# Two attention layers on one image per core: one table for all eight PSUM banks, a shorter start, new orders

**Profiler page.** The page is one execution under the profiler, slowest core; times in us unless marked ns, Lnnn a source line. Parts: engine busy times, 40 slices in busy tenths (PEclk is TensorE's granted clock), DMA queues, the critical chain, the costliest instruction groups (busy, mean ns, idle before and its releaser), DMA issues.

```text
span 222.2 us, 3487 instructions; the slowest of 8 cores (217.9 to 222.2 us)
## 1 busy us (share of the span) xinstructions
PE 207.4 (93%) x1263; PEld 135.6 (61%) x1263; DVE 171.5 (77%) x281; ACT 111.4 (50%) x205; POOL 133.3 (60%) x81
## 2 busy tenths in 40 slices
PE   8979998899999999999959999999999679999994
PEld 8976655559554364534536474545445358999993
DVE  1681499788999898964999489699965578998663
ACT  2041422553754366776736668478611326756720
POOL 8980457209999989999699999004000003486660
PEclk9979999799999999999996999999999996999999
DMA  4940497931244100000000000000000000001102
GB/s 120 261 149 0 106 217 183 228 83 38 54 102 109 27 3 1 0 3 3 0 3 1 0 1 3 1 2 0 3 0 3 0 0 0 0 4 47 50 25 70
DMA packets 8177, 10.56 MB, mean 48 GB/s; under 512 B 2848, under 2 KB 4896, under 8 KB 8160
## 3 DMA queue, kind: packets, MB, share of 16 engines
q1 hardware_dynamic: 6512, 7.38, 12.5%
q0 software_dynamic: 1072, 2.89, 5.5%
q10 hardware_dynamic: 576, 0.07, 0.2%
HBM read 2.92 MB, written 1.05 MB: 18 GB/s over the span
## 4 chain that ended last, share of the span: by engine, by line
PE 80%; DVE 8%; DMA 5%; ACT 3%; issue 2%; SPq 1%; DVEq 0%; ACTq 0%
PE st L485 16%; PE pv L497 13%; PE work L549 13%; PE pv L508 10%; PE work L643 6%; PE work L601 3%; DMA y<-in_x 3%; PE pv L461 3%; PE work L614 2%; PE work L651 2%; DVE acc L988 2%; PE work L580 2%; PE work L572 2%; PE st L475 2%; DMA qs<-mrow 2%
## 5 line engine op out<-in xcount | busy, mean ns | idle before, releaser
L686 ACT ACTIVATE probs<-st 128x512 f32<-128x512 f32 x144 | 80.2, 597 | 47.3 <-PE st L485 37.5
L838 DVE TENSOR_REDUCE mpart<-work 128x1 f32<-128x512 f32 x128 | 78.7, 678 | 7.0 <-PE work L549 7.0
L789 POOL TENSOR_TENSOR acc<-acc,probs 128x1024 f32<-128x1024 f32 x28 | 67.2, 2428 | 2.1 <-ACT probs L686 0.5
L485 PE MATMUL st<-qs,ks 128*128 128x512 f32 x128 | 53.5, 457 | 2.1 <-DMA qs<-mrow 1.5
L549 PE MATMUL work<-ks,qs 128*128 128x512 f32 x128 | 46.0, 433 | 0.1
L485 PEld LDWEIGHTS st<-qs,ks 128*128 128x128 f32 x128 | 23.0, 192 | 32.6 <-ACT probs L686 27.0
L789 POOL TENSOR_TENSOR acc<-probs 128x1024 f32<-128x1024 f32 x8 | 20.4, 2557 | 23.5 <-ACT probs L686 21.7
L810 POOL TENSOR_TENSOR acc<-probs 128x1024 f32<-128x1024 f32 x4 | 9.5, 2381 | 41.0 <-ACT ks L688 41.0
L497 PE MATMUL pv<-probs,vt 128*32 128x512 f32 x256 | 33.2, 603 | 0.0
L549 PEld LDWEIGHTS work<-ks,qs 128*128 128x128 f32 x128 | 25.0, 200 | 10.2 <-DVE mpart L838 4.9
L988 DVE TENSOR_TENSOR acc<-acc,probs 128x1024 f32<-128x1024 f32 x18 | 24.9, 1411 | 0.8
(11 more groups left out here) (104 smaller groups left out, 248.7 us busy)
## 6 DMA issues: line engine op xcount, KB each, us to landing
y<-in_x SPq DMA_DIRECT2D x4, 256.0 KB, 5.7
qs<-part_hi SPq DMA_DIRECT2D x16, 64.0 KB, 2.0
qs<-part_lo SPq DMA_DIRECT2D x16, 64.0 KB, 2.0
ks<-attn POOLq DMA_DIRECT2D x8, 128.0 KB, 3.8
qs<-attn SPq DMA_DIRECT2D x16, 64.0 KB, 2.0
ks<-part_lo POOLq DMA_DIRECT2D x7, 128.0 KB, 4.1
wqkv<-in_qkv_wT SPq DMA_DIRECT2D x1, 768.0 KB, 9.7
ks<-part_hi POOLq DMA_DIRECT2D x6, 128.0 KB, 4.4
```

What stands on the lines that cost most here:

```text
L485: mm(bank, ks[g][:, j, blk * P:(blk + 1) * P], qs[g][:, c, j, :], start=True, stop=True).then_inc(s_st, 1)
L686: last = nc.scalar.activation(probs[:, n % PRING, part], bank, ACT.Exp)
L789: pool.tensor_tensor(a, first, probs[:, n % PRING, :], ALU.add).then_inc(s_addp, 1)
L838: last = dve.reduce_max(mpart[:, TB * j + tb, half:half + 1], bank, AX.X)
```

**Timings so far.**

| what | before |
|---|---|
| median of 3 runs | 222.49 us (222.4 to 224.24) |
| the profiled execution's own time | 223.97 us |
| its span on the slowest core | 222.2 us |
| PE (TensorE) busy | 207.4 us, 93% |
| DVE (VectorE) busy | 171.5 us, 77% |
| POOL (GpSimd) busy | 133.3 us, 60% |
| ACT (ScalarE) busy | 111.4 us, 50% |
| mean granted TensorE clock, by core | 0.969 to 0.991 |

**Reference program.**

```python
# x: (8, 256, 32, 32), T = 1024 positions
h = group_norm(x, 32 groups) * gn_w + gn_b
qkv = qkv_w @ h + qkv_b                       # 8 heads of 32 channels
w = softmax((q * s).T @ (k * s)), s = 32 ** -0.25
x = x + proj_w @ (v @ w.T) + proj_b           # the first layer
q, k, v = Wq @ x, Wk @ x, Wv @ x              # 32, 32 and 256 channels
x = x + gamma * (v @ softmax(q.T @ k).T)      # the second layer, one head
```

**Change tried.**

- One PSUM tensor of eight banks. The string `banks` names the bank of every entry that takes one, in TensorE's order; `take_bank` waits until the last user of the same bank has been read.
- The query stacks aren't filled any more, and the key stacks only in rows 96 and 97. The score matmuls read 96 rows (`M`) or 98 rows (`S`), where they read 128.
- The root of the variance comes from ScalarE (`Sqrt`), its reciprocal from VectorE, and one Newton step follows instead of three.
- `qkv_w` comes in two loads, queries and keys first, then values. ScalarE scales one half of the first, GpSimd the other.
- The terms of a softmax sum that TensorE adds itself (`ADDER` with a T) are an entry of their own (`ST`), ahead of `SUM`, into the same bank. `SUM` has its own semaphores.
- Warm-up matmuls (`AWAKE`): 17, 10, 3, 10 instead of 17, 13, 6, 18.
- New orders of all engines but GpSimd.

```diff
-NEWTON = 3
+NEWTON = 1
...
-ST_BANKS, WORK_BANKS = 2, 5
+BANKS = 8
...
-AWAKE = (17, 13, 6, 18)
+AWAKE = (17, 10, 3, 10)
...
+    "banks": ("0123456701 2345701234 5761234572 6135047623 1540275603 5104327651 3706425370 1564273016 "
...
-    "tensor": ("F6 X M4 F M3 F M F M3 X M5 S2 M S2 M2 S2 M4 F M S M2 S2 M S M2 S M S M X M S M2 X M4 S M4 S M "
...
+    "tensor": ("F7 M8 F M8 X M S X M2 S M S3 M3 S M2 S M S M2 S M S2 M4 X M S3 F M S M4 S M X S3 M3 S M2 F M2 S "
...
+    "Z": [e for ci in range(len(CHUNKS))
+          for e in [("ST", ci, blk) for blk in range(1, SB) if ADDER[ci][blk] == "T"] + [("SUM", ci)]],
+    "U": [("SPREAD", ci) for ci in range(len(CHUNKS))] +
...
-NO_BANK = ("S", "PV", "PV1", "PVN")
+OWN_SIGNAL = ("S", "PV", "PV1", "PVM", "PVN", "ST", "SUM")
 SCALAR_USES = ("VT", "SPREAD2")
+
+
+def opener(ci):
+
+    return next(e for e in TENSOR_CHAINS["Z"] if e[1] == ci)
+
+
+def takes_bank(e):
+
+    if e[0] in ("PV", "PV1"):
+        return e[2] == 0
+    if e[0] in ("ST", "SUM"):
+        return e == opener(e[1])
+    return e[0] != "PVN"
+
+
+def bank_numbers():
+
+    return [int(d) for d in TURNS["banks"].replace(" ", "")]
...
+    takers = [e for e in tensor_steps if takes_bank(e)]
+    bank_of = dict(zip(takers, bank_numbers(), strict=True))
+    left_by = {e: next((p for p in reversed(takers[:i]) if bank_of[p] == bank_of[e]), None) for i, e in enumerate(takers)}
+    filled = {e: i + 1 for i, e in enumerate(e for e in tensor_steps if e[0] not in OWN_SIGNAL)}
...
-        st = ctx.enter_context(nc.psum_tensor("st", [P, ST_BANKS, HALF], F32))
-        work = ctx.enter_context(nc.psum_tensor("work", [P, WORK_BANKS, HALF], F32))
-        pv = ctx.enter_context(nc.psum_tensor("pv", [P, HALF], F32))
+        psum = ctx.enter_context(nc.psum_tensor("psum", [P, BANKS, HALF], F32))
...
+        def take_bank(e):
+
+            last = left_by[e]
+            if last is None:
+                return
+            if last[0] == "S":
+                nc.tensor.wait_ge(s_exp, HALF_NO[last[1:]] + 1)
+            elif last[0] == "PV":
+                nc.tensor.wait_ge(s_copy0, last[1] + 1)
+            elif last[0] == "PV1":
+                assert last[1] < LAST
+                nc.tensor.wait_ge(s_copy1, last[1] + 1)
+            elif last[0] in ("ST", "SUM"):
+                nc.tensor.wait_ge(s_recip, last[1] + 1)
+            else:
+                wait_used(nc.tensor, last)
...
+            w_v = qkv_wT.rearrange("(k p) o -> p k o", p=P)
+            sp.dma_start(wqkv[:, :, 0:2 * C], w_v[:, :, 0:2 * C]).then_inc(s_wqk, 16)
+            sp.dma_start(wqkv[:, :, 2 * C:3 * C], w_v[:, :, 2 * C:3 * C]).then_inc(s_wv, 16)
...
-                at = HALF_NO[n, half]
-                if at >= ST_BANKS:
-                    pe.wait_ge(s_exp, at - ST_BANKS + 1)
-                bank = st[:, at % ST_BANKS, :]
+                take_bank(("S", n, half))
+                dst = bank(("S", n, half))
...
-                mm(bank, ks[g][:, j, blk * P:(blk + 1) * P], qs[g][:, c, j, :],
+                mm(dst, ks[g][0:ROWS, j, blk * P:(blk + 1) * P], qs[g][0:ROWS, c, j, :],
...
+            def add_to_totals(ci, blk, term):
+
+                opens = blk == min([b for b in range(1, SB) if ADDER[ci][b] == "T"] + [SB])
+                if opens:
+                    pe.wait_ge(s_const, 16 * CONSTS)
+                    take_bank(opener(ci))
+                totals = bank(opener(ci))
+                for q in range(PIECES):
+                    for j in range(GH):
+                        col = (j % 2) * HALF + q * PIECE
+                        last = mm(totals[CH * j:CH * (j + 1), 0:PIECE], pick[:, q, :], term[j // 2][:, col:col + PIECE],
+                                  start=(opens and q == 0), stop=(blk == SB and q == PIECES - 1),
+                                  tile_position=(0, CH * j))
+                return last
+
+            def direct_term(ci, blk):
+
+                wait_exp(pe, unit_no(ci, blk, 1))
+                term = [probs[:, unit_no(ci, blk, pair) % PRING, :] for pair in range(2)]
+                add_to_totals(ci, blk, term).then_inc(s_direct, 1)
+
+            def sum_up(ci):
+
+                for pair in range(2):
+                    wait_add(pe, ci, before(ci, SB), pair)
+                add_to_totals(ci, SB, [acc[:, ci % 2, pair, :] for pair in range(2)]).then_inc(s_sum, 1)
...
-                    last = mm(bank, qs[g][:, c, j, tb * P:(tb + 1) * P], ks[g][:, j, half * HALF:(half + 1) * HALF],
+                    last = mm(dst, qs[g][0:STACK, c, j, tb * P:(tb + 1) * P], ks[g][0:STACK, j, half * HALF:(half + 1) * HALF],
...
-                        pe.wait_ge(s_scaled, 1 + KT)
+                        pe.wait_ge(s_scaled, 2)
+                        pe.wait_ge(s_scaled0, 1)
...
+                    pe.wait_ge(s_wv, 16)
...
+                    nc.scalar.activation(std[:, :], bank(("G2",))[:, 0:KT], ACT.Sqrt).then_inc(s_std, 1)
...
-            act.wait_ge(s_wqkv, 16)
-            for k in range(KT):
-                nc.scalar.mul(wqkv[:, k, 0:2 * C], wqkv[:, k, 0:2 * C], SCALE).then_inc(s_scaled, 1)
+            act.wait_ge(s_wqk, 16)
+            nc.scalar.mul(wqkv[:, 1, 0:2 * C], wqkv[:, 1, 0:2 * C], SCALE).then_inc(s_scaled, 1)
...
-                pool.wait_ge(s_ones, 2 * i + 2)
-                pool.memset(ks[i][STACK:P, :, :].bitcast(F32), 1.0).then_inc(s_ones, 1)
-                pool.wait_ge(s_ones, 2 * i + 3)
-                pool.memset(qs[i][STACK:P, :, :, :].bitcast(F32), 0.0).then_inc(s_ones, 1)
-
+                pool.wait_ge(s_ones, i + 2)
+                pool.memset(ks[i][STACK:ROWS, :, :].bitcast(F32), 1.0).then_inc(s_ones, 1)
+            pool.wait_ge(s_ones, 2 + GROUPS)
+            pool.wait_ge(s_wqk, 16)
+            pool.tensor_scalar(wqkv[:, 0, 0:2 * C], wqkv[:, 0, 0:2 * C], SCALE, None, ALU.mult).then_inc(s_scaled0, 1)
...
-            def affine(bank):
-
-                var = bank[:, 0:KT]
+            def affine(src):
+
+                var = src[:, 0:KT]
+                dve.wait_ge(s_std, 1)
+                dve.reciprocal(rstd[:, :], std[:, :]).then_inc(s_rsqrt, 1)
                 dve.tensor_scalar(half_var[:, :], var, -0.5, None, ALU.mult).then_inc(s_rsqrt, 1)
-                dve.tensor_scalar(rstd[:, :].bitcast(I32), var.bitcast(I32), -0.5, float(0x5F3759DF), ALU.mult,
-                                  ALU.add).then_inc(s_rsqrt, 1)
                 for i in range(NEWTON):
...
+            def invert_sums(ci):
+                wait_summed(dve, ("SUM", ci))
+                if ci > 1:
+                    wait_filled(dve, ("SPREAD", ci - 2))
+                dve.reciprocal(recs[:, ci % 2, :], bank(opener(ci))[:, 0:PIECE]).then_inc(s_recip, 1)
```

More of the change, by code:

```diff
@@ L168 @@
          [("LO", n, half) for n, half in HALVES if n >= L0_UNITS],
-    "R": [e for e in TENSOR_CHAINS["U"] if e[0] != "SPREAD2"] + [("FIN",), ("PVM",)],
+    "R": [(what, ci) for ci in range(len(CHUNKS)) for what in ("SUM", "SPREAD")] +
+         [e for e in TENSOR_CHAINS["U"] if e[0] in ("SUM1", "SPREAD1")] + [("FIN",), ("PVM",)],
 }
@@ L324, in attention @@
         s_copy1 = sem("s_copy1")
+        s_direct = sem("s_direct")
+        s_sum = sem("s_sum")
+        s_recip = sem("s_recip")
         s_addp = sem("s_addp")
@@ L345, in wait_summed, with bank @@
         def wait_summed(eng, e):
-            wait_filled(eng, e)
+            if e[0] == "SUM":
+                eng.wait_ge(s_sum, e[1] + 1)
+            else:
+                wait_filled(eng, e)
+        def bank(e):
+            return psum[:, bank_of[e], :]
+        def take_bank(e):
[11 more added lines that the diff above has]
+                nc.tensor.wait_ge(s_recip, last[1] + 1)
+            else:
+                wait_used(nc.tensor, last)
         def wait_exp(eng, n, halves=2):
@@ L361, in wait_add, with before @@
                 eng.wait_ge(s_addd[ci, pair], 16 * ADDER[ci][:blk + 1].count("D"))
+        def before(ci, blk):
+            return max(b for b in range(blk) if ADDER[ci][b] != "T")
         def wait_added(eng, n):
@@ L366, in wait_added @@
             if ADDER[ci][max(blk, 1)] == "T":
-                wait_summed(eng, ("SUM", ci))
+                eng.wait_ge(s_direct, direct.index((ci, blk)) + 1)
             else:
@@ L474, in scores_by_key @@
                         s0 = (4 * part + 2 * half + q) * P
-                        last = mm(bank[:, q * QUARTER:(q + 1) * QUARTER], ks1[:, s0:s0 + P],
-                                  qs1[:, c * QUARTER:(c + 1) * QUARTER], start=True, stop=True)
+                        last = mm(dst[:, q * QUARTER:(q + 1) * QUARTER], ks1[0:ROWS, s0:s0 + P],
+                                  qs1[0:ROWS, c * QUARTER:(c + 1) * QUARTER], start=True, stop=True)
                     last.then_inc(s_st, 1)
@@ L492, in product_l0 @@
                 if blk == 0:
-                    if ci > 0:
-                        pe.wait_ge(s_copy0, ci)
+                    take_bank(("PV", ci, 0))
```

(65 more changed lines are left out.)

85 lines of the change are left out of this document (39 added, 46 removed), and 24 rows, old and new, of the table TURNS.

**Outcome.** Run time went down by 4.7%.

The changed kernel takes 212.75 us (median of 4 runs, 212.61 to 212.77 for the three undisturbed ones), beside 222.7 us before: a ratio of 0.9534, with a 95% interval of 0.9496 to 0.9573. That is 4.7% faster. The profiled execution took 212.77 us.

What follows compares the result with a forecast made beforehand. It took the start's chain of small steps and TensorE's warm-up to hold the first projection, and reciprocal waits as longest behind it: 222.5 - 3.3 (start) - 2.2 (banks, orders) = 217.0 us, 8 chances in 10 between 211.5 and 221.0.

Steps and rivals of the forecast that it cites:

- The start comes 3.3 us earlier: At the kernel's start: the first projection begins at 15.3 us instead of 18.6, 3.3 us less.
- the first halves of `h`: In the start, written by ScalarE: expected at 15.3 us, where they were there at about 16.3 before.
- The root and Newton term: In the start: two Newton rounds fewer save at least 0.7 us; against that, the square root's 1.28 us table load.
- The warm-up, now 20 records: TensorE's matmuls ahead of the first projection: about 3.2 us instead of 5.89 us, off the path.
- These 3.3 us go through to the end: From first projection to kernel end: the sum takes the start's whole 3.3 us off 222.5 us.
- Banks and orders are worth 2.2 us: Behind the start: freer banks and new orders save waits, estimated at 2.2 us; matmuls, adds and maxima same in number.
- The direct terms, multiplied ahead of the sum, shorten that one wait: At a softmax sum: direct terms multiplied earlier should shorten TensorE's longest wait, 2.6 us for the reciprocals.
- The other side: new waits and a lower clock: Bank waits cost 5 us, half clock in first projections 3 us: 225 us; slower by over 1% given 0.07.
- a term that mostly vanished: The start's term in the sum: first projection earlier, 3.3 us less.
- a term nearly four times too small: The term for waits saved behind the start by freer banks and new orders: 2.2 us less.

**Why the prediction was right, and where it wasn't.**

The main cause of the measured gain, 222.7 to 212.75 us, is one that no single part carries: new orders in which TensorE runs up to six key scores ahead of their exponentials, with a bank table that gives them the room. With the start of before put back, and only the orders and the table kept, the ratio was 0.9476 (0.9419 to 0.9533), no slower than with everything (0.9534). With only the new start kept, it was 0.9899 (0.9843 to 0.9956). With the new orders, but two banks for key scores and six for all else, it was 1.1161 (1.1082 to 1.124): 249.01 us, with TensorE waiting 11.3 us in 25 waits for exponentials. So the orders without the room cost 12%, and with it they give nearly 5%. That it is the running ahead that gains, and not something else in the new orders, is argued from two numbers and not shown by a run of its own: key scores under way (never more than 2 before, more than 2 at 65 of 128 starts after), and the time that the 128 key score matmuls are busy, 53.5 us before, 53.6 with only the new start, 45.0 with only the new orders and the table, 45.2 with everything, and 57 to 58 with the new orders on the divided banks.

**The start comes 3.3 us earlier.** It was 2.6 us on the core whose rows the forecast had used, 2.3 on a core whose clock was up, and 1.95 in the mean of the eight. The forecast put the first halves of `h` (the normalized input) at 15.3 and the projection with them; they came just before 16. `var_eps` (two small columns of the group norm) did fall from 2.33 to 0.17 us, as forecast, but 1.6 us of that lay on the way from the last moments to the second group matmul, and 0.8 us of these went to the input, whose last moments began at 9.60 us in place of 8.79. The root and Newton term was mis-sized. From the end of the second group matmul to the start of `h` it was 2.50 us before (13.01 to 15.51) and 2.85 us after (12.19 to 15.04): two Newton rounds fewer save 1.2 us, at 0.58 each, and the table load of 1.28 us with the root and the reciprocal costs 1.5. So `h` begins only 0.5 us earlier, and 2.1 of the 2.6 us come from the shorter warm-up, behind which TensorE had held the projection back. The warm-up, now 20 records, took 4.11 us and not 3.2, as it ran partly at the lower clock; its end at 16.17 and the projection's start meet.

**These 3.3 us go through to the end.** This is the step that failed. With the old orders the new start gave about 1%, some 2.2 us (ratio 0.9899), and over 4 us between cores of equally high clock (a median of 214.4 beside 219.3 us at 0.988 or more), more than its lead at the first projection; why more, no run shows. Under the new orders it gave no measurable time. On a core at full clock a lead of 2.3 us at the first projection is 0.9 us at the first exponential, 1.7 us at 100 us, and 0.7 us in the span. The forecast missed a second table load: the square root comes with a table of its own, and ScalarE loads the exponential's again, for 1.28 us, right ahead of the first exponential. With the old orders that load ran in idle time. With the new ones it stood in the way, though only some 0.5 us of it stayed. In the Trainium skill, the page ScalarE: Activation LUTs (section Table sets: the hidden batching unit) has `exp` and then `sqrt` as two loads, being in different sets; the trace agrees, with loads at 12.17 and at 39.9 us of 1.28 us each. The larger loss, about 1 us, is an add of VectorE at 130 us that took 3.63 us beside an add of GpSimd, in place of 1.51.

**Banks and orders are worth 2.2 us.** The right thing, and far too small. Divided by the kernel with the new start alone, the whole kernel is at 0.9534 / 0.9899 = 0.963, or some 8 us. The forecast took one row, the wait of 2.64 us for the reciprocals, as the measure of what there was. Another row points much nearer to the gain: weight loads for key scores waiting 27.0 us for exponentials, 57 times at most 0.8 us each. None of those is large, and they hardly show as idle matmuls (0.4 us on core 0): TensorE's idle time fell only from 14.8 to 12.8 us, and the key scores' busy time by 8.3 us. After the change these waits come to 7.3 us, and new ones of 7.0 us stand before query scores. The row doesn't give the size: with the old orders and eight common banks it fell to 11.4 us, and the key scores' busy time only to 51.5.

**The direct terms, multiplied ahead of the sum, shorten that one wait.** They couldn't: the wait was for the first chunk's reciprocals, and only the last chunk has direct terms (its row in `ADDER` alone ends in T). Nor could it be had by itself. With only that wait taken out of the old orders (reciprocals one add earlier, their product seven entries later) the kernel was slower, 227.13 us, ratio 1.0133. TensorE then stood for 2.94 us at a matmul of query scores, since VectorE, busy with adds, had no bank free in time.

**The other side: new waits and a lower clock.** The clock fell less often, not more. On core 0 of before it stood at 1.2 GHz for 3.4 us at about 40, 115 and 183 us; on core 0 after the change not once within its span. What a fall costs can be read between cores of before, which do the same work: on cores 0 and 2 VectorE reaches the reciprocals together at 112.5 us, core 0 falls at 115.0 and is 1.3 us behind from then on, falls at 183.2, and is 2.7 us behind at the end (220.6 and 217.9 us). The slowest core before, with a fall in the warm-up too, is at 222.2, so about 4.3 us of the time before were falls that the best core was spared. After the change the slowest core is 2.2 us behind the best (211.0 and 208.8 us). Between the best cores the change gives 217.9 - 208.8 = 9.1 us. So about 2 us of the gain in the profiled execution are clock, and some 9 us are work order, banks and start (the best core of before had one fall too, at 40.0 us). Cores with a clock of 0.998 or more agree: 218.0 and 218.2 us before, 208.0 to 210.6 us after. New waits came, such as 6.1 us of weight loads for query scores behind maxima, but they cost less than what went away.

The time, 212.75 us, lies within the range given, 211.5 to 221.0, near its edge. The likeliest value, 217.0 us, was the sum of a term that mostly vanished and a term nearly four times too small. It forecast 5.5 us of gain and 9.95 came. That the time stayed inside the range is owed to two errors of opposite sign, and so in part to luck.

In the Trainium skill, the page Perfetto Trace Analysis (section Matmul Optimizations) says to ensure that all 8 PSUM banks are used. This case bears that out only with a second condition. Eight banks were in use before as well; what counted was who may take them, and an order of work that takes them (0.9534 with both, 1.1164 with the orders alone).

What stays open: how much a table by a simple rule would give under the new orders, what in the new orders gives the gain, since they were only changed as a whole; where in the second layer the last 1 us arises (from the last copy of the first layer to the last step of VectorE core 0 took 52.5 us before and 50.0 us after, but 1.4 us of these 2.5 are the fall of the clock at 183 us); and what the common banks give under the old orders, as only one of those six runs was undisturbed.

**What to carry to other kernels.**

Many short waits on a two-deep buffer are a limit on running ahead, and they can point to more than the one long wait that catches the eye. They may hide in the busy time of pipelined matmuls, so look at the weight loads too. Change the division of a buffer and the order of work together: here the new orders alone cost 12%. A start made earlier is worth what the next stages can take up: look for what follows behind it, here a table load and an add that met another. Taking away one gap of an in-order engine can move it: here the engine that frees the buffers was busy with adds, and a longer gap came.

**What the runs showed that was not expected.**

- Two adds that meet cost one of them a whole wait. VectorE's add of two 128x1024 operands takes 1.2 us by itself and up to 3.6 us beside an add of GpSimd, and GpSimd's takes 3.38 in place of 2.38 us when it began second. The Trainium skill's page SBUF — State Buffer (section Who interferes with whom) says that a VectorE instruction with two SBUF inputs contends with a GpSimd instruction that reads SBUF. The traces agree, with 3.63 us where GpSimd's add ran from 130.56 us.
- The tiny `var_eps` (128x2) took 2.33 us while GpSimd filled a stack, and 0.17 us with no fill beside it. Before the change it ended at 12.16 or 12.17 us on all eight cores, though it began anywhere from 9.46 to 10.91; the fill beside it ended at 12.14.
- A fill of 2 rows took GpSimd as long as one of 32, 3.5 us (two of them 7.07 us). Time came only from leaving fills out.
- The same gap in TensorE's work is followed by a fall of the clock on some cores and not on others: at 115.0 us on core 0 and 116.7 us on core 4 of before, and not on core 2, after a wait of 2.6 to 2.7 us for the same reciprocals on each of the three.
